# First WKV stage and first expert layer of a four-layer block: another inverse, another order of loading, and sums written by accumulating scatters

## What was changed

In the first WKV stage the denominator is no longer inverted by DVE's reciprocal: ACT takes exp(-ln(den)) as a guess (three instructions for each group), and DVE improves it by one Newton step of two instructions. The factor of the time embedding moves from DVE to ACT's copy. The products that POOL made for each group (own terms, ekv) are made by DVE in bulk, one instruction for the first batch and one for the other three, and POOL's copy of the scan input is gone; the scans read ek and ekv where they lie. The first batch is clamped and scanned ahead of the other three. POOL gathers layer 2's weight rows in this stage instead of beside the first expert tiles.

In the first expert layer each tile's result is scaled by its slots' shares when ACT copies it out of PSUM; the shares are brought into slot order by 16 matmuls, as the token numbers are. POOL adds the tile to x in DRAM by an indirect DMA that accumulates; the next copy waits until it has landed. At the end x is loaded back in 8 transfers; the 16 gathers and the 16 multiply-adds on DVE are gone. The rounding and turning of layer 2's units 1 to 4 and of layer 3's first unit come behind the start of layer 1's routing, and x's sigmoid ahead of them.

```diff
-        ys0 = nc.dram_tensor("ys0", [T0 * P, CH], FP32, kind="Internal").ap()
+        x_sum = nc.dram_tensor("x_sum", [1 + TOK + P, CH], FP32, kind="Internal").ap()
...
-            sp.dma_start(c_rows0[0:1, :], zeros[0:1, 0:CH]).then_inc(c_rows_put, 16)
+            sp.dma_start(c_rows0[0:1, :], zeros[0:1, 0:CH]).then_inc(zeros_put, 16)
             sp.dma_start(slots1[0:TOK, :].rearrange("(p r) c -> p (r c)", p=P), zeros).then_inc(zeros_put, 16)
             for src, dst in ((w1_0_in, w1_0), (w3_0_in, w3_0), (w2_0_in, w2_0)):
                 sp.dma_start(dst, src).then_inc(ld_w0, 16)
+            sp.dma_start(x_sum[1:1 + TOK, :], x_in).then_inc(x_sum_set, 16)
+            sp.dma_start(x_sum[1 + TOK:, :], zeros[:, 0:CH]).then_inc(x_sum_set, 16)
...
-            def store_results(S, ys, t, made):
-                sp.wait_ge(S.y_sb, made)
-                sp.dma_start(ys[bass.ds(t * P, P), :], y_b[:, :]).then_inc(S.y_out, 16)
...
+            sp.wait_ge(S0.up_ps, T0)
             for src, dst in ((w1_1_in, w1_1), (w3_1_in, w3_1), (w2_1_in, w2_1)):
+                if dst is w2_1:
+                    sp.wait_ge(S0.y_ps, T0)
                 sp.dma_start(dst[:, :, 0:1, :], src[:, :, 0:1, :]).then_inc(ld_shared1, 16)
...
-            for t, e0, e1 in ((0, 1, 2), (2, 2, 3), (TILES - 1, 3, 5), (TILES - 1, 5, 7), (TILES - 1, 7, 9)):
-                sp.wait_ge(gathered[t], 32)
-                if e0 >= 3:
-                    sp.wait_ge(gather_used, TILES)
+            sp.wait_ge(S0.y_out, 16 * T0)
+            for t in range(TILES):
+                sp.dma_start(x_tok[:, t, :], x_sum[1 + t * P:1 + (t + 1) * P, :]).then_inc(x_summed[t], 16)
+            for e0, e1 in ((1, 2), (2, 3), (3, 5), (5, 7), (7, 9)):
                 for src, dst in ((w1_1_in, w1_1), (w3_1_in, w3_1), (w2_1_in, w2_1)):
                     sp.dma_start(dst[:, :, e0:e1, :], src[:, :, e0:e1, :]).then_inc(ld_w1, 16)
...
-            def wkv_inputs(n, j, g, first=False):
-                if not first:
-                    pool.wait_ge(bwd_scanned[1], n)
-                pool.tensor_tensor(scan_in[:, 1, :], row(ek, g), ones_row, ALU.mult).then_inc(scan_ready, 1)
-                if not first:
-                    pool.wait_ge(bwd_scanned[0], n)
-                pool.tensor_tensor(scan_in[:, 0, :], row(ek, g), row(v_cb, g), ALU.mult).then_inc(scan_ready, 1)
-                if not first:
-                    pool.wait_ge(own_added, n)
-                pool.tensor_tensor(own, row(ratio, j), row(v_cb, g), ALU.mult).then_inc(own_ready, 1)
...
-            wkv_inputs(0, 0, 0, first=True)
-            wkv_inputs(1, BATCH, BATCH)
-            pool.wait_ge(ek_exp, 2)
-            pool.wait_ge(euk_exp, EUK0)
-            with pool.Fori(1, BATCH) as b:
-                for k in range(KT):
-                    wkv_inputs(KT * b + k, k * BATCH + b, k * BATCH + b)
+            pool.wait_ge(idx2_set, 1)
+            pool.wait_ge(zeros_put, 32)
+            pool.wait_ge(x_sum_set, 32)
+            for r in range(2 * U2 - 2):
+                gather2(r, raw2[:, r, :], ld_raw2)
...
-            pool.wait_ge(c_rows_put, 16 * (1 + TILES))
+            pool.wait_ge(c_rows_put, 16 * TILES)
+            pool.wait_ge(cT_turned, TILES)
+            for r in range(2 * U2 - 2, 2 * U2):
+                gather2(r, raw2[:, r, :], ld_raw2)
...
+            def add_to_x(t):
+                pool.wait_ge(S0.y_sb, t + 1)
+                pool.indirect_dma_start(
+                    out=x_sum, out_offset=bass.IndirectOffsetOnAxis(ap=sum_row[:, t:t + 1].bitcast(U32), axis=0),
+                    in_=y_b[:, :], in_offset=None, compute_op=ALU.add).then_inc(S0.y_out, 16)
+            pool.wait_ge(x_sum_set, 32)
...
             for g in range(GROUPS):
                 pool.wait_ge(S0.xT_ps, g + 2)
                 gather_x0(g + 2)
-                add_own_terms(GROUPS + g, g, meanwhile=(2 * g, 2 * g + 1) if g < U2 else ())
+                if g > 0:
+                    add_to_x(g - 1)
+                add_own_terms(GROUPS + g, g)
...
-            def gather_back(t):
-                for rows, slot in ((back_a, slot_a), (back_b, slot_b)):
-                    pool.indirect_dma_start(
-                        out=rows[:, t, :], out_offset=None, in_=ys0,
-                        in_offset=bass.IndirectOffsetOnAxis(ap=slot[:, t:t + 1].bitcast(U32), axis=0))\
-                        .then_inc(gathered[t], 16)
...
                     pool.wait_ge(S0.xT_ps, t)
                     gather_x0(t)
-                if j == LAYERS * GROUPS - 1:
-                    pool.wait_ge(S0.y_out, 16 * T0)
-                    gather_back(0)
+                if j < LAYERS * GROUPS - 1:
+                    add_to_x(t - 3)
+                if j == LAYERS * GROUPS - 2:
+                    add_to_x(t - 2)
                 add_own_terms(j, j % GROUPS)
-            for t in range(1, TILES):
-                gather_back(t)
...
-            unit3_result(0, 0)
-            load_unit3(2, 0)
             pool.wait_ge(routed, 2)
             for t in range(TILES // 2):
                 scatter1(t)
+            unit3_result(0, 0)
+            load_unit3(2, 0)
+            for t in range(TILES // 2, TILES - 1):
+                scatter1(t)
             unit3_result(1, 1)
             load_unit3(3, 1)
-            for t in range(TILES // 2, TILES - 1):
-                scatter1(t)
+            scatter1(TILES - 1)
             unit3_result(2, 0)
             load_unit3(4, 0)
-            scatter1(TILES - 1)
...
-                pe.wait_ge(own_ready, n + 1)
-                pe.matmul(ps_num[i], ident[:, :], own, start=False, stop=True).then_inc(own_added, 1)
+                pe.wait_ge(own0_made, 1 if b == 0 else 2)
+                pe.matmul(ps_num[i], ident[:, :], own0[:, j, :], start=False, stop=True).then_inc(own_added, 1)
...
+            pe.wait_ge(shares_placed, 1)
+            for i in range(2 * TILES):
+                mm = pe.matmul(psF[:, :, :], at_offset[:, i, :], share_in_tile[:, i, :, :],
+                               start=(i == 0), stop=(i == 2 * TILES - 1))
+            mm.then_inc(shares_turned, 1)
...
-            for u in range(U2):
-                turn_unit2(u, first=(u == 0))
+            turn_unit2(0, first=True)
+            turn_group(LAYERS * GROUPS - 1)
...
             score(1, TILES - 1)
+            turn_unit2(1)
             rank(1)
             pe.wait_ge(ld_shared1, 16 * 3)
             gate_up(S1, 0, F1, *w1e(0), first=True)
+            turn_unit2(2)
             x_turn(S1, 1, shared)
+            for u in (3, 4):
+                turn_unit2(u)
...
+            step1(1, 0, 0, shared, 0, first=True)
+            for t in range(2, AHEAD - 1):
+                step1(t, 0, 0, shared, t - 1)
+            step1(AHEAD - 1, 0, 0, expert, AHEAD - 2)
+            pe.wait_ge(ld_w1, 16 * 3)
+            step1(AHEAD, 1, 0, expert, AHEAD - 1)
+            turn_unit3(AHEAD)
+            pe.wait_ge(ld_w1, 16 * 3 * 2)
+            step1(AHEAD + 1, 2, 1, expert, AHEAD + 1)
             pe.wait_ge(ld_w1, 16 * 3 * 5)
...
+            def guess_inverse(n):
+                if n > 0:
+                    act.wait_ge(den_guessed, n)
+                act.wait_ge(sums_joined, n + 1)
+                act.activation(log0, ps_den[n % 2], ACT.Relu, bias=least[:, 0:1]).then_inc(den_clamped, 1)
+                act.wait_ge(den_clamped, n + 1)
+                act.activation(log0, log0, ACT.Ln, bias=least[:, 1:2]).then_inc(den_logged, 1)
+                act.wait_ge(den_logged, n + 1)
+                act.activation(guess0[n % 2], log0, ACT.Exp, scale=-1.0).then_inc(den_guessed, 1)
...
+            act.wait_ge(consts, 17)
+            guess_inverse(0)
+            guess_inverse(1)
             act.wait_ge(ld_x, 16)
             act.activation(sig0[:, :, :], x_tok[:, :, :], ACT.Sigmoid).then_inc(sig_done, 1)
-            keep_group(0, 0)
+            act.preload_act_table_set("natural_log_exp_and_others")
+            keep_group0(0)
             for b in range(1, BATCH + 1):
-                for n in range(KT * b - 1, min(KT * b + 1, GROUPS)):
-                    keep_group(n, n % KT * BATCH + n // KT)
+                for n in range(KT * b, min(KT * b + KT, GROUPS)):
+                    guess_inverse(n)
+                    keep_group0(n - 1)
+                if b == BATCH:
+                    keep_group0(GROUPS - 1)
                 for t in (2 * b - 2, 2 * b - 1):
...
-                act.activation(y_b[:, :], psY[:, :], ACT.Copy).then_inc(S.y_sb, 1)
+                act.activation(y_b[:, :], psY[:, :], ACT.Copy, scale=scale).then_inc(S.y_sb, 1)
...
-                keep_y(S0, t - 1, None if first else t - 1)
+                if first:
+                    act.wait_ge(shares_known, 1)
+                keep_y(S0, t - 1, None if first else t - 1, col(share_of, t - 1))
...
-            for u in range(3):
-                result_unit2(u)
-                keep_unit2(u)
```

(227 more changed lines are left out.)

111 lines of the change are left out of this document (53 added, 58 removed).

## What the kernel has to compute

```python
def _bi_wkv(r, k, v, w, u, time_emb):          # r = x; k = v = side input (4, 256, 256)
    tf = jax.nn.sigmoid(jnp.sum(time_emb, axis=-1))[:, None, None]
    decay = jnp.exp(-jnp.exp(w.astype(jnp.float32)))[None, :] * (0.5 + 0.5 * tf[:, :, 0])
    ek = jnp.exp(jnp.minimum(kf, 30.0))
    ekv = ek * vf
    ...                                        # nf, df: a = a * decay + ekv_t, b = b * decay + ek_t over time
    ...                                        # nb, db: the same, backward
    euk = jnp.exp(jnp.minimum(u.astype(jnp.float32)[None, None, :] + kf, 30.0))
    num = nf + nb - ekv + euk * vf
    den = df + db - ek + euk
    base = jax.nn.sigmoid(r.astype(jnp.float32)) * (num / jnp.maximum(den, 1e-08))
    out = base * (0.8 + 0.2 * tf)

def _L0_ffn_ref(hidden_states, gate_w, w1, w2, w3):     # 8 experts, the best two of each token
    scores = x @ gate_w.T
    mult, sel = _masked_sampling_omp(scores)
    h = jax.nn.silu(jnp.einsum('th,efh->etf', x, w1)) * jnp.einsum('th,efh->etf', x, w3)
    y = jnp.einsum('etf,ehf->eth', h, w2)
    coef = (jax.nn.one_hot(sel, gate_w.shape[0], dtype=x.dtype) * mult[..., None]).sum(axis=1)
    ...                                                 # sum over the experts of coef * y

x = x + _L0_ffn_ref(_L0_cond_ref(x, side, side, ...), ...)
x = x + _L1_ffn_ref(_L1_cond_ref(x, side, side, ...), ...)    # 8 experts, the best one, and a shared expert
```

## The kernel as it stood

| | |
|---|---|
| time, median of 3 runs | 532.02 us (531.55 to 533.2) |
| profiled execution | 531.91 us, span 530.3 us |
| busy | PE 440.9 us (83%), DVE 451.8 (85%), ACT 242.4 (46%), POOL 211.4 (40%) |
| chain that ended last | PE 49%, DVE 32%, issue 7%, DMA 5%, ACT 3%, POOL 3% |
| first scan, in the chain | 13.25 us |
| end of the first WKV's last division, in the chain | 60.2 us |
| first gather of a tile for the experts | 79.2 us |
| last product of the 23 tiles | ends at 234.1 us |
| start of layer 1's routing on DVE | 271.2 us |
| store of a tile's result by SP, from issue to landing | 1.8 us (median of 23) |

### One profiled run, no edit

How to read it: one execution, slowest core, us unless ns; L and a number is a source line. 1 busy time by engine, 2 the same in 40 slices (tenths; PEclk the granted TensorE clock), 3 DMA queues, 4 the chain that set the end, 5 groups by cost and what they waited for, 6 DMA issues and landing times.

```text
span 530.3 us, 7615 instructions
## 1 busy us (share of the span) xinstructions
PE 440.9 (83%) x1918; PEld 286.3 (54%) x1919; DVE 451.8 (85%) x768; ACT 242.4 (46%) x470; POOL 211.4 (40%) x245
## 2 busy tenths in 40 slices
PE   0777616999999999963578999997799999999987
PEld 0655403566656556531565667664465655665655
DVE  3999886889999999997678999676998979998974
ACT  4211333444444466533644445554357856632321
POOL 4434003887666666558518556178001100000000
PEclk9989756999999999995559999996999999999998
DMA  8993100231111111126587232230000000000000
GB/s 258 434 431 117 40 0 20 76 95 59 40 40 40 40 40 40 40 80 216 186 323 303 88 109 89 85 89 0 2 0 0 0 1 0 11 10 20 10 12 20
DMA packets 20759, 45.89 MB, mean 87 GB/s; under 512 B 3137, under 2 KB 14274, under 8 KB 20226
## 3 DMA queue, kind: packets, MB, share of 16 engines
q1 hardware_dynamic: 15458, 32.80, 16.7%
q0 software_dynamic: 4128, 11.80, 7.6%
q10 hardware_dynamic: 1152, 1.05, 0.6%
HBM read 37.39 MB, written 8.26 MB: 86 GB/s over the span
## 4 chain that ended last, share of the span: by engine, by line
PE 49%; DVE 32%; issue 7%; DMA 5%; ACT 3%; POOL 3%; DVEq 1%; SPq 0%; ACTq 0%; POOLq 0%
PE psA L655 14%; PE psB L655 13%; PE psY L655 12%; PE psH L603 5%; DVE spare L1330 3%; DVE later L1290 3%; DVE big L1496 2%; PE psX L603 2%; DVE qs L1477 2%; DVE acc L1304 2%; DMA xg<-c_rows,token_of 1%; DVE later L1321 1%; DMA v_cb<-side_in 1%; DVE both_b L1523 1%; DVE spare L1321 1%
## 5 line engine op out<-in xcount | busy, mean ns | idle before, releaser
L655 PE MATMUL psA<-big,xgT 128*128 (+3 forms) x220 | 85.5, 500 | 1.7 <-ACT xgT L977 1.6
L655 PE MATMUL psB<-big,xgT 128*128 (+3 forms) x220 | 81.9, 483 | 0.0
L655 PE MATMUL psY<-big,hT_b 128*128 (+3 forms) x280 | 68.5, 386 | 1.5 <-ACT hT_b L990 0.8
L655 PEld LDWEIGHTS psB<-big,xgT 128*128 128x128 f32 (+1 forms) x220 | 36.9, 168 | 36.1 <-issue 25.9
L655 PEld LDWEIGHTS psY<-big,hT_b 128*128 128x128 f32 (+1 forms) x280 | 51.2, 194 | 8.0 <-issue 1.5
L977 ACT ACTIVATE xgT<-psX 128x256 f32<-128x256 f32 (+1 forms) x55 | 20.8, 378 | 72.5 <-PE psX L603 72.5
L655 PEld LDWEIGHTS psA<-big,xgT 128*128 128x128 f32 (+1 forms) x220 | 34.0, 169 | 25.4 <-issue 15.7
L1304 DVE RECIPROCAL acc<-acc 128x256 f32<-128x256 f32 x24 | 41.8, 1742 | 1.2 <-POOL acc L439 1.0
L586 POOL TENSOR_TENSOR v_cb<-ek,ratio (+1 forms) x16 | 10.9, 700 | 79.1 <-ACT ek L1244 77.6
L459 POOL DMA_INDIRECT xg<-c_rows,token_of x23 | 25.0, 1087 | 38.9 <-DVE token_of L1412 27.6
L439 POOL TENSOR_TENSOR acc<-acc,ratio 128x256 f32<-128x256 f32 x24 | 24.2, 1009 | 39.5 <-DVE acc L1298 39.3
(11 more groups left out here) (272 smaller groups left out, 1025.3 us busy)
## 6 DMA issues: line engine op xcount, KB each, us to landing
big<-w_in SPq DMA_DIRECT2D x3, 4096.0 KB, 27.3
big<-w_in SPq DMA_DIRECT2D x6, 704.0 KB, 9.4
spare<-w3q_in POOLq DMA_DIRECT2D x12, 256.0 KB, 3.0
ys<-y_b SPq DMA_DIRECT2D x23, 128.0 KB, 1.8
big<-w_in SPq DMA_DIRECT2D x3, 768.0 KB, 11.6
big<-w_in SPq DMA_DIRECT2D x6, 352.0 KB, 3.8
big<-w_in SPq DMA_DIRECT2D x3, 384.0 KB, 5.1
x_tok<-x_in SPq DMA_DIRECT2D x1, 1024.0 KB, 9.5
```

What stands on the lines that cost most here:

```text
L655: mm = pe.matmul(ps, a, b, start=(i == 0), stop=(i == len(terms) - 1))
```

## Timing with the edit

The kernel now needs 3.3% less time.

The changed kernel took 514.55 us (median of 4 runs, 513.9 to 518.2), the kernel before in the same session 532.61 (531.55 to 533.59): a ratio of 0.967, 95% interval 0.963 to 0.972. The profiled execution took 514.71 us, its span is 513.0 us. Busy: PE 433.3 us (84%), DVE 436.7 (85%), ACT 256.3 (50%), POOL 214.5 (42%). The chain that ended last is now PE 54%, DVE 27%, issue 7%, ACT 5%, DMA 4%, POOL 2%.

What follows compares the result with a forecast made beforehand. DVE was taken to pace the first WKV, with PE next, and PE's turning and scoring the handover. From 532 us, 8 gained in the WKV, 3 lost over the tiles and 12 gained at the handover gave 515 us, range 503 to 528.

Steps and rivals of the forecast that it cites:

- First WKV: First WKV stage: DVE sets the pace; cheaper inverse, faster scans and earlier start, less the bulk products, gain 8 us.
- The scans and the earlier start: First WKV: scans run a little faster without POOL beside them and the first starts earlier, about 3 us together.
- The bulk products: First WKV: DVE takes over these products, an estimated 4.5 us by the same rate for each element.
- PE becomes the next limit: First WKV: PE, busy 27.6 of 37 us before the change, limits the stage next after DVE.
- The 23 tiles: Expert tiles: one more POOL scatter in each step and a single result buffer, 3 us lost with the placing of shares.
- the fear that the forecast named for every step: Expert tiles: copy, scatter and landing exceed a step, losing 1.5 us in each of 23, giving 547 us; slower had chance 0.11.
- Handover to layer 1: Last division to layer 1's routing: routing some 16 us sooner, about 4 given back by moved weight units, 12 us gained.
- the 4 us: Layer 1, behind the routing's start: the weight units moved there give back about 4 us of the 16 gained.

Runs made afterwards that it cites:

- the two edits that shortened the stop: Changed kernel with ACT's copy of weight unit 3 moved ahead of unit 5's rounding arguments: 515.94 us; or without DVE's work on layer 3's fifth unit: 514.02 us.

## Review

### Why the prediction was right, and which of its sizes were off

**The outcome.** The time fell from 532.6 to 514.6 us (ratio 0.967, 0.963 to 0.972) for two causes that runs could price: ACT's guess and two fused DVE instructions in place of DVE's clamp and reciprocal, and an accumulating scatter in place of 16 gathers and 16 multiply-adds. With the clamp and reciprocal put back alone the kernel took 522.8 us, 8.2 more; with the store, gathers and multiply-adds put back alone 524.1 us, 9.5 more. The two sum to 17.8 of the 18.1 us gained. What else the change does must then nearly cancel, as far as the spread of the runs (1.4 to 5.6 us for these three kernels) lets one add them. The forecast of 515 us was met this closely by luck: errors of about 4 us in two of its terms had opposite signs.

**First WKV: mechanism right, size too small.** The forecast was that DVE sets the pace, that two fused instructions in place of clamp and reciprocal (0.40 and 1.75 us for each of eight groups) save 9.5 us, and that with faster scans and an earlier start on one side and the bulk products that DVE takes over on the other some 8 us remain. Tile 0's first product came 11.9 us earlier. The fused instructions took 0.41 and 0.43 us, not 0.48, so 10.5 us fell away and not 9.5. The scans and the earlier start were put at 3 us together and gave 5.9: the first scan began 2.7 us sooner, and the 32 scans took 21.4 us in place of 24.6, with POOL's products no longer beside them (that these were the reason was not tried alone). The bulk products cost DVE 1.73 + 1.75 us for three batches and 0.7 us each for the first, 4.9 in place of the estimated 4.5. That estimate doesn't follow from the rate it names: 16 blocks of 256 columns at 0.48 us would be 7.7 us, and it came near because a long instruction cost less for each column, 1.75 us for 1536. The forecast also said that PE becomes the next limit, and this held. With the Newton step's two instructions left out DVE had 6.7 us less to do and the stage ended only 1.7 us sooner, PE busy 95% and DVE 72% of it. And with clamp and reciprocal put back alone DVE had 10.5 us more to do and the stage ended only 7.7 us later. So the 10.5 us of DVE time were worth 7.7 us of the stage: past that point PE's sums and ACT's guess hold it.

The Trainium skill, page "VectorE: DVE Perf Modes", section "First, the fixed hardware budget", says that the reciprocal is an iterative divide with a repeat count of 8. This trace agrees that it is a slow operation: 1.75 us for 128x256, where a fused multiply on the same shape takes 0.41 to 0.43.

**The 23 tiles: right in size, other in place.** The forecast was 3 us lost over the tiles, because POOL gets a scatter in each step and the result buffer is single. POOL did rise, from 30.5 of 48 us beside the tiles to 42.8. That is 5.7 us for each step, where the forecast had 5. But the step was 6.36 us in the changed kernel, and it was 6.36 us with the store put back in place of the scatter, where POOL was busy 30.4 of 48 us: DVE and PE, busy 98% and 97%, set it, and the scatter's 1.6 us fit beside them. From tile 0's gate product to the last division of the later WKVs, whose groups run beside the tiles, the changed kernel lost 4.4 us, and the kernel with the store put back 1.5. So 2.9 us are the scatter's, and they fell at the two ends: between the first two divisions, 7.3 us in place of 6.4, and between the last but one and the one ahead of it, 7.7 in place of 5.7. The other 1.5 us fell between the last two divisions, 5.74 us with and without the scatter and 4.19 before. There DVE now rounds layer 2's first unit (2.2 us) ahead of the last division, where the kernel before did so behind it:

```profile
238.49 1.39 DVE L1298 TENSOR_TENSOR_SCAN acc<-decay,later,spare 128x256 f32<-128x256 f32 x2
240.44 1.75 DVE L1304 RECIPROCAL acc<-acc 128x256 f32<-128x256 f32 x1 [0.55 <-POOL acc L439]
```

The timeline of the changed kernel at the last tiles:

```profile
220.31 1.57 POOL L461 DMA_INDIRECT x_sum<-y_b,spare  x1 [0.97 <-ACT y_b L1068]
...
224.09 0.47 ACT L1068 ACTIVATE y_b<-psY,spare 128x256 f32<-128x256 f32 x1 [3.20 <-DMA x_sum<-y_b,spare]
224.84 1.58 POOL L461 DMA_INDIRECT x_sum<-y_b,spare  x1 [2.96 <-ACT y_b L1068]
...
227.21 1.75 DVE L1346 RECIPROCAL acc<-acc 128x256 f32<-128x256 f32 x1 [2.69 <-POOL acc L428]
...
230.77 1.15 DVE L1740 SCALAR_TENSOR_TENSOR r<-spare,r 128x512 f32<-128x512 bf16 x1
231.95 1.10 DVE L1741 SCALAR_TENSOR_TENSOR r<-spare,r 128x512 f32<-128x512 bf16 x1
232.97 1.74 DVE L1346 RECIPROCAL acc<-acc 128x256 f32<-128x256 f32 x1
```

The last tile's copy follows the one ahead of it after 4.5 us, sooner than a step, so ACT waits 3.20 us for the scatter to land; POOL then issues the last scatter ahead of the WKV product that DVE needs, and DVE waits 2.69 us. This is the fear that the forecast named for every step (547 us, if copy, scatter and landing exceed a step). A copy waited for a scatter to land once in 23 tiles: a copy of 0.46 us and a landing 3.8 us after issue stay inside a step of 6.36.

**Handover to layer 1: gross gain right, what it gives back too small.** The forecast was that without gathers and multiply-adds the routing follows the last division after about 12 us, 16 us sooner, and that the weight units moved behind the routing give back 4. Measured from the end of the last division the routing came after 11.3 us, where it had been 28.6: 17.3 us less. PE paces it now, as forecast: it was busy 12.0 of the 12.4 us up to the routing. It ran at a granted clock of 0.50, the level of 1.2 GHz, which the forecast did not consider; no run here shows this stretch at the other level. With gathers and multiply-adds back, in the new order, it came after 23.8 us, so 12.5 us are the scatter's and 4.8 the order's. The term that was mis-sized is the 4 us: 8.1 were given back up to layer 1's sixth tile, 7.5 of them in one place, between two gate products of layer 1 that stood 12.15 us apart, before 4.67. PE stood 6.14 us there until ACT had copied a unit of layer 3's weights out of PSUM; only then could it turn one more, which the moved order makes it turn in addition to the one due. The next two groups of four products took 2.55 and 1.99 us instead of 1.35 each, at a granted clock of 0.50 for the first 3.8 us. With that unit finished ahead of the routing by all engines the two products were 4.76 us apart, so this cause is shown; but the kernel then took 518.8 us, 4.2 more than the changed one. Giving back 7.5 us is no fault of the change that could simply be mended: the unit's work is paid there or ahead of the routing, and of the two places tried behind the routing was the cheaper.

**The sum.** By stretches: -11.9 + 4.4 - 17.3 + 8.1 - 0.6 = -17.3 us of the span, against the forecast's -8 + 3 - 16 + 4 = -17. The gain of the first WKV was put 4 us too small and so was what the moved units give back; the other errors, 1.4 us more lost over the tiles, 1.3 more gained up to the routing and 0.6 behind, nearly cancel too.

**What stays open.** Layer 1's later steps are shared between the tiles and the weight units' own chain of load, DVE, ACT and POOL, and no run separated the two. The four runs of one kernel spread over 0.7 to 7.5 us (4.3 for the changed kernel), so differences under 2 us, such as those of the two edits that shortened the stop, are not settled.

### What to carry to other kernels

Price a removed instruction by the next limit of its stage, not by its own busy time: 10.5 us of DVE time were worth 7.7 here, and the next 6.7 only 1.7. A scatter that accumulates can take the place of a gather at the end of a stage when its landing fits a step of the loop; look then at the first and the last step, where the loop's slack is missing. Work that is moved behind a critical point has to be caught up at some step, and where several engines finish there almost together, relieving one of them shows little: each of two such edits took 1.9 us off a step that had grown by 7.5.

### What the runs showed of the hardware that was not expected

**Some of DVE's scans slow down beside POOL's products, and the products beside them.** Groups of the kernel before at 100 to 124 us, where POOL also gathered weight rows between its products:

```profile
L439 POOL TENSOR_TENSOR acc<-acc,ratio 128x256 f32<-128x256 f32 x4 | 3.0, 742 | 0.1
...
L1290 DVE TENSOR_TENSOR_SCAN later<-decay,r 128x257 f32 x4 | 2.7, 668 | 0.0
```

The same groups of the changed kernel, at the same times:

```profile
L1332 DVE TENSOR_TENSOR_SCAN later<-decay,r 128x257 f32 x4 | 4.6, 1150 | 0.0
...
L428 POOL TENSOR_TENSOR acc<-acc,ratio 128x256 f32<-128x256 f32 x4 | 4.3, 1074 | 0.7 <-DVE acc L1340 0.7
```

The scan goes from 0.67 to 1.15 us and the product from 0.74 to 1.07. Of the other three scans of a group one goes from 0.69 to 0.83 us, and two stay at 0.73 to 0.75, although a product overlaps one of them by 0.55 us. The cause is not the scatter: with the store in its place the two shown read 1.15 and 1.08, and so they do at 185 to 209 us of the kernel before, when its gathers of weight rows are over. In the trace of before those gathers lie beside the scans, and the products beside DVE's addition and reciprocal; without the gathers POOL makes its products at once, beside the scans. The Trainium skill, page "SBUF — State Buffer", section "SBUF: two separate sides", says that DVE and GpSimd share a port pair as an exclusive lock, which a DVE instruction with two SBUF inputs takes against a GpSimd one that reads SBUF. The traces agree in so far as the two shown lengthen each other when they overlap; that it is a lock was not tried.

**An accumulating scatter of 128 rows of 1 KB costs POOL 1.60 us to issue, a gather 1.02, and lands 3.8 us after issue** (median), where SP's plain store landed after 1.8. POOL's groups in the page of the changed kernel:

```profile
L461 POOL DMA_INDIRECT x_sum<-y_b,spare x23 | 36.8, 1599 | 12.7 <-ACT y_b L1068 7.5
...
L443 POOL DMA_INDIRECT xg<-c_rows,token_of x23 | 23.5, 1023 | 20.2 <-PE psB L749 7.0
```

**At a stop of PE its granted clock halves, and it stays there for some time after PE is busy again.** Windows of the changed kernel from the end of the 6.14 us stop, and then behind it:

```profile
284.00:287.80 3.80, 3.80 (x11) 2.83 (x12) 3.70 (x5) 1.14 (x3) 2.60 (x3) 0.50 0.13 16
287.80:290.00 2.20, 2.20 (x8) 1.40 (x7) 0.60 (x2) 0.98 (x2) 1.25 (x1) 0.70 0.23 91
290.00:300.00 10.00, 10.00 (x51) 7.72 (x50) 9.16 (x15) 5.36 (x14) 4.74 (x6) 1.00 0.36 105
```

The clock is 0.50, the level of 1.2 GHz, for at least 3.8 us and back at 2.4 GHz by 290. The same shows in the first WKV: there PE stood 4.57 us, while DVE made a bulk product and then waited for x's sigmoid on ACT, and PE then had 0.51 from 24.3 to 29.8 us. Behind the stops of 6.23 and 3.87 us at the end of the expert tiles the clock stayed at 0.50 for the whole way to the routing, with PE busy 12.0 of 12.4 us.
